# Experts' rows fetched by tile through a table of tokens, in place of rows scattered into the tiles' slots; two DMA entries of layer 1 exchanged

## The chip, the cores and the metric

The kernel runs on one core of one Trainium2 chip. The metric is the device time of one execution in microseconds (us). The five engines of the core are TensorE (PE; its weight loads are PEld), VectorE (DVE), ScalarE (ACT), GpSimd (POOL) and SyncE (SP). SyncE issues the hardware-queued DMAs; GpSimd issues the indirect ones, whose rows are named by a table of indices, through a queue of its own. All engines run their own instruction streams and wait for each other on semaphores.

## The reference

Four stages act on x of 8 x 512 tokens by 256 (B, S, D), each added to x: cross-attention to a context, a mixture of experts, a second cross-attention, and a gated network with weights and activations rounded to fp4 in blocks of 16. What the change touches is the mixture of experts:

```python
logits = z @ router_w + router_b                  # z: the normalised x; E = 8 experts
top_vals, top_idx = top_k(logits, 2)              # each token goes to 2 of the 8
gating = softmax(where(keep, logits, -1e30))
h = relu(z @ w1[e] + b1[e])                       # hidden size 1024
y = h @ w2[e] + b2[e]
out = sum over e of gating[:, e] * y[e]
```

All products are in float32; the kernel makes each from a high and a low half of both operands (three matmuls), so that each weight is split into a `hi` and a `lo` tensor.

## The kernel before, in words

The program runs five stages after each other: attention of layer 0 (to 508 us), `moe_route` with the fp4 weights (to 622 us), `moe_experts` (to 1173 us), attention of layer 1 (to about 1697 us), and the fp4 network.

**Routing.** VectorE finds each token's two experts and counts, with TensorE, the place of each of the 8192 (token, choice) pairs: pairs of one expert fill tiles of 256 slots, 39 tiles at most (`SLOT_TILES`), each tile of one expert. `slot` (L1476) is that place. SyncE fills a DRAM table `z_rows` of 39 x 256 rows of 258 numbers (the normalised row, its token, its gate) with rows that stand for nothing (L1403, two DMAs of 5.0 MB), and stores x into the sum `x_sum` (L1406). VectorE also quantizes the first of three fp4 weight matrices here; the block ends when all of it is done. The next block, `Fp4Weights.halves`, quantizes the other two on VectorE, turns them on TensorE, makes high halves on ScalarE and low halves on VectorE (L922), and stores them (`kept`, L909). GpSimd meanwhile issues 32 of 64 indirect DMAs (`scatter_rows`, L1320), each of 128 rows into their slots of `z_rows`, and the other 32 at the start of `moe_experts`.

**Experts.** Tile i's weights come as w1 and w2 of 1 MB each (L1662, L1666). ScalarE copies them in 8 pieces to `w_hi` (L1763), VectorE (even pieces, L1811) and GpSimd (odd pieces, L1717) subtract for `w_lo`. TensorE runs, for 8 blocks c of the hidden size, `first_product(i, c)` and `second_product`, four blocks behind; in the sixth block it turns the next tile's rows (`turn(i + 1)`, L1870), which ScalarE and VectorE split. The rows z of a tile are loaded by SyncE two tiles ahead (`load_tokens`, L1683, into one of two buffers), after the buffer was turned and after GpSimd has kept that tile's token and gate columns (`keep`, L1725, L1726). GpSimd adds the result rows of tile i - 1 to `x_sum` with two indirect DMAs (`add_rows`, L1734) between its second and third low piece; its `keep` waits until these have landed. SyncE's order for a tile is b1, z, w1, w2, b2, each behind its own waits, and each holds up what follows.

**Attention** (lines 350 to 700) works on 8 images in turn, from orders written out by hand (`ORDERS`, one for each layer, one text for each engine). In SyncE's text `ST g` loads the stacked rows of queries and keys of a group g of heads (L402, four DMAs), and `IM g` writes group g's row of maxima, which VectorE makes with `RMT g` (L570), into the query operand (L410, two DMAs); a mark ' names the next image. TensorE's `S g` (L664) needs both of its group.

Of the kernel before, what the change touches and what calls it, by code (L numbers as in the profile page):

```python
# [202 lines left out]
def ordered(text):  # L203

    items = []
    for word in text.split():
# [63 lines left out]
        ST1' IM3 SPK1' SPQ1' IM0' ST2' ST3' IM1' SPK0'' SPQ0'' CL''' ST0'' IM2'""",  # L270
# [556 lines left out]
class Fp4Weights:  # L827
# [67 lines left out]
    def halves(self, beside):  # L895

        nc, banks, groups = self.nc, self.banks, self.groups

        def shaped(bank, n, like):
            flat = bank[:, :, :].rearrange("p a b -> p (a b)")[:, 0:n]  # L900
            return flat.rearrange("p (a b) -> p a b", b=P) if len(like.shape) == 3 else flat

        with nc.Block() as block:
            @block.sync
            def _(sp):
                for m in range(3):
                    sp.wait_ge(self.lo_made, max(n for n, g in enumerate(groups) if g[0] == m) + 1)
                    for part in (2 * m, 2 * m + 1):
                        sp.dma_start(self.kept[part], self.parts[part][:, :, :].bitcast(F32)).then_inc(self.stored, 16)  # L909
                sp.wait_ge(self.stored, 16 * len(self.parts))  # L910

            @block.gpsimd
            def _(pool):
                beside(pool)

            @block.vector
            def _(dve):
                self.quantize(dve, 1)
                self.quantize(dve, 2)
                for n, (_, _, hi, lo, width) in enumerate(groups):  # L920
                    dve.wait_ge(self.hi_made, n + 1)
                    nc.vector.tensor_tensor(lo, shaped(banks[n % 2], width, lo), hi.bitcast(F32),  # L922
                                            ALU.subtract).then_inc(self.lo_made, 1)

            @block.tensor
            def _(pe):
                for n, (m, sources, _, _, _) in enumerate(groups):
                    pe.wait_ge(self.quantized, m + 1)
                    if n >= 2:
                        pe.wait_ge(self.lo_made, n - 1)  # L930
                    for j, src in enumerate(sources):
                        last = nc.tensor.transpose(banks[n % 2][:, j, :], src, self.ident)
                    last.then_inc(self.turned, 1)

            @block.scalar
            def _(act):
                for n, (_, _, hi, _, width) in enumerate(groups):
                    act.wait_ge(self.turned, n + 1)
                    nc.scalar.activation(hi, shaped(banks[n % 2], width, hi), ACT.Copy).then_inc(self.hi_made, 1)
# [355 lines left out]
SLOTS = SLOT_TILES * SLOT_TOKENS  # L1295

ZW = D + 2
# [8 lines left out]
BESIDE_FP4 = 32  # L1306
HALF_NT = NT // 2


def scatter_rows(nc, pool, z_rows, routed, c):  # L1310


    z, slot, second_gate, regated, scattered = routed
    half, first_of_half = c // HALF_NT, c % HALF_NT == 0
    if half >= TOPK and first_of_half:
        ts = slice(c - NT, c - NT + HALF_NT)
        pool.wait_ge(scattered[half - TOPK], 16 * HALF_NT)
        nc.gpsimd.tensor_copy(z[:, ts, D + 1], second_gate[:, ts]).then_inc(regated, 1)
        pool.wait_ge(regated, half - TOPK + 1)
    nc.gpsimd.indirect_dma_start(z_rows, bass.IndirectOffsetOnAxis(ap=slot[:, c:c + 1], axis=0),  # L1320
                                 z[:, c % NT, :], None).then_inc(scattered[half], 16)


def moe_route(nc, stats, x_sb, ident, shift, rstd, route_in, routed, z_rows, x_sum, tile_expert, fp4_in,
              fp4_kept):
# [3 lines left out]
    with ExitStack() as ctx:  # L1329
# [6 lines left out]
        nowhere = sb("nowhere", [P, ST, ZW])  # L1336
# [5 lines left out]
        z, slot, second_gate, regated, scattered = routed  # L1342
# [14 lines left out]
        slot_f = sb("slot_f", [P, TOPK * NT])  # L1357
        past = sb("past", [P, SLOT_TILES, E - 1])
# [23 lines left out]
        x_kept = sem("x_kept")  # L1382
        nowhere_made = sem("nowhere_made")
        filled = sem("filled")
        chain_sem = sem("chain")
        loads = 5
        first_gate = z[:, :, D + 1]
# [3 lines left out]
        with nc.Block() as block:  # L1391
            @block.sync
            def _(sp):
# [6 lines left out]
                sp.wait_ge(nowhere_made, 2)  # L1400
                rows = z_rows.rearrange("(i t p) w -> t p i w", t=ST, p=P)
                for t in range(ST):
                    sp.dma_start(rows[t], nowhere[:, t, :].unsqueeze(1).broadcast_to([P, SLOT_TILES, ZW])  # L1403
                                 ).then_inc(filled, 16)
                for b in range(B):
                    sp.dma_start(x_sum[b * S:(b + 1) * S, :].rearrange("(t p) d -> p t d", p=P),  # L1406
                                 x_sb[:, b * TB:(b + 1) * TB, :]).then_inc(x_kept, 16)

            @block.gpsimd
            def _(pool):  # L1410
                nc.gpsimd.memset(nowhere[:, :, :], 0.0).then_inc(nowhere_made, 1)
                pool.wait_ge(nowhere_made, 1)
                nc.gpsimd.iota(nowhere[:, :, D], [[P, ST]], base=B * S, channel_multiplier=1,
                               allow_small_or_imprecise_dtypes=True).then_inc(nowhere_made, 1)
                nc.gpsimd.memset(ones[:, :], 1.0).then_inc(ones_ready, 1)
                nc.gpsimd.iota(z[:, :, D], [[P, NT]], base=0, channel_multiplier=1,
                               allow_small_or_imprecise_dtypes=True)

            @block.vector
            def _(dve):  # L1420
# [48 lines left out]

                dve.wait_ge(ranked, 1)  # L1470
# [5 lines left out]
                v.tensor_copy(slot[:, :], slot_f[:, :])  # L1476
# [8 lines left out]
                dve.wait_ge(gap_exp_ready, 1)  # L1485
                chain.then(v.tensor_scalar(total_exp[:, :], gap_exp[:, :], 1.0, None, ALU.add))
                chain.then(v.reciprocal(first_gate, total_exp[:, :]))
                v.tensor_tensor(second_gate[:, :], first_gate, gap_exp[:, :], ALU.mult)

            @block.scalar  # L1490
            def _(act):
# [17 lines left out]
                nc.scalar.activation(gap_exp[:, :], gap[:, :], ACT.Exp).then_inc(gap_exp_ready, 1)  # L1509

# [52 lines left out]

        def scatter(pool):
            pool.wait_ge(filled, 16 * ST)
            for c in range(BESIDE_FP4):
                scatter_rows(nc, pool, z_rows, routed, c)
            pool.wait_ge(x_kept, 16 * B)

        fp4.halves(scatter)  # L1570


def moe_experts(nc, ident, tile_expert, routed, weights, z_rows, x_sum):
# [4 lines left out]
    with ExitStack() as ctx:  # L1578
# [13 lines left out]
        z = ring("z", [P, ST, ZW])  # L1592
        token, gate = ring("token", [P, ST], U32), ring("gate", [P, ST])
# [60 lines left out]
        def _(sp):  # L1654
# [31 lines left out]
            def body(i, half, r, first, last):  # L1686
# [3 lines left out]
                if ahead:  # L1690
                    load_tokens(i + AHEAD, r)
                    load_weights(i + AHEAD, r)
# [6 lines left out]
            for scattered in routed[4]:  # L1699
                sp.wait_ge(scattered, 16 * HALF_NT)  # L1700
# [326 lines left out]
```

## Time and profile before

| | |
|---|---|
| median of 3 runs | 1961.04 us (1957.1 to 1971.72) |
| the profiled execution | 1968.41 us, its span 1966.6 us |
| granted clock of TensorE, mean | 0.911 of full speed |
| busy: PE, DVE, ACT, POOL | 1679.5, 1562.6, 1193.0, 777.9 us |
| the experts' block begins | 622.4 us |
| span of attention 0; routing and weights; experts; attention 1; network | 508; 114; 551; 524; 270 us |

The profile is of one execution. Its views are the page (busy time, costliest groups), the timeline of an engine, the waits, the times of DMAs from issue to landing, and sums by window. A DMA's landing is counted from the start of its issue. In a row, `x8` is a count, and what stands in brackets is idle time before the instruction and what ended it. Times in a text without a window are from the start of the span.

### The profile page before, as it was taken

The numbers are of one execution on the slowest core, as the hardware profiler recorded it, in microseconds if no ns is written. First come the engines' busy times: TensorE is split into PE (matmuls) and PEld (weight loads), VectorE is DVE, ScalarE is ACT, GpSimd is POOL, SyncE is SP. The second block draws the span as 40 slices with busy tenths as digits, with TensorE's granted clock in tenths as the row PEclk, the third lists the DMA queues.
The fourth block names the chain that finished last, engine by engine and source line by source line (L and its number), as shares of the span: only waits on it lengthen the run. The fifth ranks groups of instructions, "written<-read, shape, count | busy, mean of one in ns | idle before, by whom it ended". The sixth has DMA issues, their size and how long they took to land. (4 is left out here: it accounts for less than half of the span.)

```text
span 1966.6 us, 32727 instructions
## 1 busy us (share of the span) xinstructions
PE 1679.5 (85%) x11222; PEld 1167.0 (59%) x11222; DVE 1562.6 (79%) x2646; ACT 1193.0 (61%) x1784; POOL 777.9 (40%) x606
## 2 busy tenths in 40 slices
PE   2999999999721399999999954999999999599997
PEld 1444444444311399999999952444444443399997
DVE  5788888887663289999999956878877888489995
ACT  2587777767301277777777732767767676455653
POOL 4223222310037577777777752111211210145553
PEclk8799999999855699999999986789989999799998
DMA  6443434440586477777777735444443462000000
GB/s 197 123 127 117 124 110 126 135 114 18 144 225 226 161 225 222 219 218 224 220 217 216 218 88 176 120 123 120 118 98 109 106 179 66 33 6 22 16 21 22
DMA packets 180292, 262.94 MB, mean 134 GB/s; under 512 B 19424, under 2 KB 115168, under 8 KB 180192
## 3 DMA queue, kind: packets, MB, share of 16 engines
q1 hardware_dynamic: 165312, 240.07, 42.5%
q0 software_dynamic: 14304, 18.69, 4.6%
q10 hardware_dynamic: 576, 2.88, 0.5%
q8 instruction: 59, 0.97, 0.2%
q14 instruction: 41, 0.34, 0.1%
HBM read 168.90 MB, written 92.16 MB: 133 GB/s over the span
## 5 line engine op out<-in xcount | busy, mean ns | idle before, releaser
L563 DVE TENSOR_REDUCE mx_l<-side_bank_l 128x1 f32<-128x512 f32 x1024 | 645.3, 682 | 108.9 <-PE side_bank_l L673 102.8
L486 ACT ACTIVATE probs_l<-s_bank_l 128x1024 f32<-128x1024 f32 x512 | 504.8, 1023 | 159.0 <-PE s_bank_l L664 146.8
L673 PE MATMUL side_bank_l<-ks_l,qs_l 48*128 48x512 f32 x1024 | 383.9, 476 | 33.9 <-DMA ks_l<-rowsK_l 26.0
L673 PEld LDWEIGHTS side_bank_l<-ks_l,qs_l 48*128 48x128 f32 x1024 | 171.3, 197 | 292.4 <-DVE mx_l L563 151.1
L664 PE MATMUL s_bank_l<-qs_l,ks_l 49*128 49x512 f32 x1024 | 322.7, 455 | 17.6 <-DMA qs_l<-mrow_l 14.1
L683 PE MATMUL side_bank_l<-probs_l,v_ones_l 128*32 128x512 f32 x2048 | 281.0, 625 | 0.6 <-DVE x_sb L590 0.6
L1717 POOL TENSOR_TENSOR e_w_lo<-e_w_raw,e_w_hi 128x512 fp32r<-128x512 f32 x152 | 226.5, 1639 | 16.3 <-ACT e_w_hi L1763 14.3
L1811 DVE TENSOR_TENSOR e_w_lo<-e_w_raw,e_w_hi 128x512 fp32r<-128x512 f32 x160 | 202.8, 1271 | 25.8 <-ACT e_w_hi L1763 25.8
L1763 ACT ACTIVATE e_w_hi<-e_w_raw 128x512 fp32r<-128x512 f32 x312 | 193.6, 622 | 30.7 <-DMA e_w_raw<-w_dram 30.3
L1775 ACT ACTIVATE e_h_bank<-e_h_bank,e_b 128x256 f32<-128x256 f32 x312 | 139.0, 445 | 111.3 <-PE e_h_bank L1862 110.8
L1860 PE MATMUL e_h_bank<-e_zT_hi,e_w_hi 128*128 128x256 f32 x624 | 179.4, 287 | 2.2 <-DVE e_zT_lo L1816 1.5
L1860 PE MATMUL e_y_bank<-e_w_hi,e_h_hi 128*128 128x256 f32 x624 | 179.8, 288 | 0.0
L1862 PE MATMUL e_h_bank<-e_zT_hi,e_w_lo 128*128 128x256 f32 x624 | 177.7, 285 | 0.0
L1861 PE MATMUL e_h_bank<-e_zT_lo,e_w_hi 128*128 128x256 f32 x624 | 177.7, 285 | 0.0
L664 PEld LDWEIGHTS s_bank_l<-qs_l,ks_l 49*128 49x128 f32 x1024 | 141.1, 193 | 60.0 <-ACT probs_l L486 27.3
L1861 PE MATMUL e_y_bank<-e_w_lo,e_h_hi 128*128 128x256 f32 x624 | 176.6, 283 | 0.0
L1862 PE MATMUL e_y_bank<-e_w_hi,e_h_lo 128*128 128x256 f32 x624 | 176.4, 283 | 0.0
L1734 POOL DMA_INDIRECT x_sum<-e_y,e_token x78 | 126.3, 1619 | 31.9 <-DVE e_y L1824 14.6
L1832 DVE CAST e_h_hi<-e_h_bank 128x512 fp32r<-128x512 f32 x156 | 106.7, 684 | 36.5 <-ACT e_h_bank L1775 35.6
L1860 PEld LDWEIGHTS e_h_bank<-e_zT_hi,e_w_hi 128*128 128x128 f32 x624 | 120.9, 194 | 4.0 <-issue 1.9
L1861 PEld LDWEIGHTS e_h_bank<-e_zT_lo,e_w_hi 128*128 128x128 f32 x624 | 121.0, 194 | 0.0
L1862 PEld LDWEIGHTS e_h_bank<-e_zT_hi,e_w_lo 128*128 128x128 f32 x624 | 120.9, 194 | 0.0
(238 smaller groups left out, 3458.6 us busy)
## 6 DMA issues: line engine op xcount, KB each, us to landing
e_w_raw<-w_dram SPq DMA_DIRECT2D x78, 1024.0 KB, 7.9
qs_l<-rowsQ_l SPq DMA_DIRECT2D x128, 192.0 KB, 3.7
ks_l<-rowsK_l SPq DMA_DIRECT2D x128, 192.0 KB, 4.6
rowsK_l<-k_hi_l SPq DMA_DIRECT2D x64, 256.0 KB
rowsQ_l<-q_hi_l SPq DMA_DIRECT2D x64, 256.0 KB
z_rows<-r_nowhere SPq DMA_DIRECT2D x2, 5031.0 KB, 40.2
e_z<-z_rows SPq DMA_DIRECT2D x39, 258.0 KB, 2.7
rowsK_l<-k_lo_l SPq DMA_DIRECT2D x32, 256.0 KB
```

Of the source, the lines that this page charges most:

```text
L486: nc.scalar.activation(probs[:, kt, 2 * pl:2 * pl + 2, :], s_bank[u % 2][:, :, :], ACT.Exp, scale=SCALE).then_inc(over("E"), 1)
L563: nc.vector.tensor_reduce(mx[:, g, at:at + 1], bank_of["X", (g, j), b][:, :], AX_X, ALU.max).then_inc(over("RX"), 1)
L664: done = nc.tensor.matmul(s_bank[u % 2][:, half, :], ks[rows_of, 2 * g + pl, kt * P:(kt + 1) * P], qs[rows_of, 2 * g + pl, :], start=True, ...
L673: nc.tensor.matmul(bank_for(b, "X", g, j)[:, :], qs[rows_of, 2 * g + pl, t * P:(t + 1) * P], ks[rows_of, 2 * g + pl, :], start=True, stop= ...
L683: done = nc.tensor.matmul(o_bank[32 * h:32 * h + 32, :], v_ones[:, kt, HG * g + h, :], probs[:, kt, h, :], start=kt == 0, stop=kt == TB - 1)
L1717: nc.gpsimd.tensor_tensor(pieces(w1_lo[r], w2_lo[r], s), pieces(w1_raw[r], w2_raw[r], s), pieces(w1_hi[r], w2_hi[r], s).bitcast(F32), ALU. ...
L1763: nc.scalar.activation(pieces(w1_hi[r], w2_hi[r], s), pieces(w1_raw[r], w2_raw[r], s), ACT.Copy).then_inc(w1_high if s < PIECES else w2_hi ...
L1775: nc.scalar.activation(h_bank_of(c), h_bank_of(c), ACT.Relu, bias=b1[r][:, c:c + 1]).then_inc(h_made, 1)
L1811: nc.vector.tensor_tensor(pieces(w1_lo[r], w2_lo[r], s), pieces(w1_raw[r], w2_raw[r], s), pieces(w1_hi[r], w2_hi[r], s).bitcast(F32), ALU. ...
L1860: nc.tensor.matmul(out, hi_w, hi_x, start=start, stop=False)
L1861: nc.tensor.matmul(out, hi_w, lo_x, start=False, stop=False)
L1862: return nc.tensor.matmul(out, lo_w, hi_x, start=False, stop=stop)
```

## The change

After the change `moe_route` is one block. SyncE stores the normalised rows, in the order of the tokens, to a DRAM table `z_table` of 4096 rows and 256 rows of zeros. VectorE computes from each place its half tile (`subtile`, 0 to 77) and its row in it. In 8 pieces of 8 x 128 pairs VectorE makes one-hot rows for half tile (`told`) and row (`row_hot`), ScalarE and GpSimd scale copies of `told` by gate and by token, and TensorE multiplies and sums: what results is, for each row of each half tile, its token and its gate (`token_of`, `gate_of`, both 128 x 78, in SBUF). The second quantization stands between the fourth and fifth piece, the third after the eighth. In the experts' loop GpSimd gathers each tile's rows with two indirect DMAs at the end of its body, two tiles ahead; SyncE loads no rows, and neither the scatters nor the waits of `keep` and `load_tokens` are left. GpSimd's loop is written out tile by tile. In layer 1's order for SyncE `IM2'` stands ahead of `ST0''`.

```diff
-        ST1' IM3 SPK1' SPQ1' IM0' ST2' ST3' IM1' SPK0'' SPQ0'' CL''' ST0'' IM2'""",
+        ST1' IM3 SPK1' SPQ1' IM0' ST2' ST3' IM1' SPK0'' SPQ0'' CL''' IM2' ST0''""",
...
-                sp.wait_ge(nowhere_made, 2)
-                rows = z_rows.rearrange("(i t p) w -> t p i w", t=ST, p=P)
-                for t in range(ST):
-                    sp.dma_start(rows[t], nowhere[:, t, :].unsqueeze(1).broadcast_to([P, SLOT_TILES, ZW])
-                                 ).then_inc(filled, 16)
+                sp.wait_ge(nowhere_made, 1)
+                sp.dma_start(z_table[B * S:, :].rearrange("(t p) d -> p t d", p=P),
+                             nowhere[:, :, :]).then_inc(z_kept, 16)
+                for b in range(B):
+                    sp.wait_ge(z_ready, (b + 1) * TB)
+                    sp.dma_start(z_table[b * S:(b + 1) * S, :].rearrange("(t p) d -> p t d", p=P),
+                                 z[:, b * TB:(b + 1) * TB, :]).then_inc(z_kept, 16)
...
+                fp4.store(sp)
+                sp.wait_ge(z_kept, 16 * (B + 1))
+                sp.wait_ge(x_kept, 16 * B)
...
+                pool.wait_ge(placed, 1)
+                for n, (cs, at) in enumerate(pieces):
+                    pool.wait_ge(gates_told, n + 1)
+                    nc.gpsimd.tensor_tensor(told[:, at, 0, :], told[:, at, 0, :],
+                                            token_id[:, cs].unsqueeze(2).broadcast_to([P, EACH, SUBTILES]),
+                                            ALU.mult).then_inc(tokens_told, 1)
...
+                for n, (cs, at) in enumerate(pieces):
+                    if n == len(pieces) // 2:
+                        fp4.quantize(dve, 1)
+                    reached(dve, inverted, n + 1 - len(pieces) // 2)
+                    v.tensor_tensor(told[:, at, 0, :],
+                                    count_up[:, 0:SUBTILES].unsqueeze(1).broadcast_to([P, EACH, SUBTILES]),
+                                    subtile[:, cs].unsqueeze(2).broadcast_to([P, EACH, SUBTILES]),
+                                    ALU.is_equal).then_inc(subtile_hot, 1)
+                    v.tensor_tensor(row_hot[:, at, :], count_up[:, :].unsqueeze(1).broadcast_to([P, EACH, P]),
+                                    row[:, cs].unsqueeze(2).broadcast_to([P, EACH, P]),
+                                    ALU.is_equal).then_inc(row_hot_made, 1)
...
+                fp4.quantize(dve, 2)
+                dve.wait_ge(inverted, len(pieces))
+                chain.then(v.tensor_tensor(token_f[:, :], places[:, 0, :],
+                                           nowhere_id[:, :, :].rearrange("p i j -> p (i j)"), ALU.add))
+                v.tensor_copy(token[:, :], token_f[:, :])
+                v.tensor_copy(gate[:, :], places[:, 1, :])
+                fp4.low_halves(dve)
...
+                    for a in range(at.start, at.stop):
+                        last = nc.tensor.matmul(places, row_hot[:, a, :], told[:, a, :, :],
+                                                start=(n, a) == (0, 0), stop=(n, a) == (len(pieces) - 1, NT - 1))
+                    last.then_inc(inverted, 1)
+                fp4.turn(pe)
...
-            def load_tokens(i, r):
-                reached(sp, z_turned, i - 1)
-                reached(sp, kept, i - 1)
...
-            def keep(i, half, r):
-
-                pool.wait_ge(z_load[r], half * 16 + 16)
+            def gather(i, r):
+                reached(pool, z_turned, i - 1)
+                pool.sem_inc(past_wait, 1)
+                for j in range(ST):
+                    n = ST * i + j
+                    nc.gpsimd.indirect_dma_start(z[r][:, j, :], None, z_table,
+                                                 bass.IndirectOffsetOnAxis(ap=token_of[:, n:n + 1], axis=0)
+                                                 ).then_inc(z_load[r], 16)
...
                 if not last:
-                    reached(pool, added, i * ST * 16)
-                    keep(i + 1, half + r, 1 - r)
-
-            for c in range(BESIDE_FP4, TOPK * NT):
-                scatter_rows(nc, pool, z_rows, routed, c)
-            keep(0, 0, 0)
-            over_tiles(pool, body)
+                    keep(i + 1, 1 - r)
+                if i + AHEAD < SLOT_TILES:
+                    gather(i + AHEAD, r)
+
+            for i in range(AHEAD):
+                gather(i, i)
+            keep(0, 0)
+            for i in range(SLOT_TILES):
+                body(i, i // 2, i % 2, i == 0, i == SLOT_TILES - 1)
```

GpSimd's order for one tile of the experts, before:

```order
L1725 CAST e_token<-e_z 128x2
L1726 COPY e_gate<-e_z 128x2
...
L1717 TENSOR_TENSOR e_w_lo<-e_w_raw,e_w_hi 128x512
...
L1717 TENSOR_TENSOR e_w_lo<-e_w_raw,e_w_hi 128x512
...
L1734 DMA x_sum<-e_y,e_token 4352x256 x2
...
L1717 TENSOR_TENSOR e_w_lo<-e_w_raw,e_w_hi 128x512 x2
```

and now:

```order
L1752 TENSOR_TENSOR e_w_lo<-e_w_raw,e_w_hi 128x512 x2
L1774 DMA x_sum<-e_y,token_of 4352x256 x2
L1752 TENSOR_TENSOR e_w_lo<-e_w_raw,e_w_hi 128x512 x2
L1767 COPY e_gate<-gate_of 128x2
L1760 DMA e_z<-z_table,token_of 128x256 x2
```

The two gathers stand behind the last low piece; what was ahead of the first piece is one copy from a table in SBUF.

SyncE's order in attention of layer 1, before:

```order
L387 DMA c_raw_l<-context_t_dram 128x512
L402 DMA qs_l<-rowsQ_l 48x2x512 x2
L402 DMA ks_l<-rowsK_l 48x2x512 x2
L410 DMA qs_l<-mrow_l 1x8x128 x2
L402 DMA qs_l<-rowsQ_l 48x2x512 x2
```

and now:

```order
L387 DMA c_raw_l<-context_t_dram 128x512
L410 DMA qs_l<-mrow_l 1x8x128 x2
L402 DMA qs_l<-rowsQ_l 48x2x512 x2
L402 DMA ks_l<-rowsK_l 48x2x512 x2
L402 DMA qs_l<-rowsQ_l 48x2x512 x2
```

The row of maxima of group 2 goes ahead of the four loads of group 0 of the next image.

## Rows read from the trace of the kernel before

**Rows 1.** By windows, experts' loop: us, busy (x) by engine, clock, DMA, GB/s:

```profile
700.00:1144.00 444.00, 434.22 (x3563) 426.65 (x3563) 411.32 (x537) 327.68 (x677) 317.25 (x283) 1.00 0.77 218
```

**Rows 2.** Timeline, VectorE: start us, us, what, [idle <-releaser]:

```profile
556.90 0.69 DVE L1471 TENSOR_TENSOR r_place<-r_rank_bank,r_base 128x512 f32<-128x512 f32 x1
560.81 0.21 DVE L1488 TENSOR_TENSOR r_second_gate<-r_z,r_gap_exp 128x32 f32<-128x32 f32 x1
...
571.34 1.75 DVE L810 TENSOR_REDUCE w_w_amax<-w_raw_u 128x96 f32<-128x1536 f32 x1 [10.32 <-PEq L1391]
...
595.53 0.96 DVE L922 TENSOR_TENSOR w_wg_lo<-w_bank,w_wg_hi 128x512 fp32r<-128x512 f32 x2
...
608.49 1.02 DVE L922 TENSOR_TENSOR w_wd_lo<-w_bank,w_wd_hi 128x512 fp32r<-128x512 f32 x2 [1.57 <-ACT w_wd_hi L939]
```

**Rows 3.** The page's costliest groups: xcount | busy, mean ns | idle before:

```profile
L1717 POOL TENSOR_TENSOR e_w_lo<-e_w_raw,e_w_hi 128x512 fp32r<-128x512 f32 x152 | 226.5, 1639 | 16.3 <-ACT e_w_hi L1763 14.3
L1811 DVE TENSOR_TENSOR e_w_lo<-e_w_raw,e_w_hi 128x512 fp32r<-128x512 f32 x160 | 202.8, 1271 | 25.8 <-ACT e_w_hi L1763 25.8
```

**Rows 4.** Timeline of GpSimd in attention of layer 0:

```profile
500.09 2.34 POOL L437 TENSOR_TENSOR oz_lo_l<-turned_l,oz_hi_l 128x1024 fp32r<-128x1024 f32 x1 [37.52 <-DVE oz_hi_l L597]
```

**Rows 5.** DMAs issued 600 to 618 us: count, KB, median us to landing:

```profile
kept_wd_lo<-w_wd_lo SPq DMA_DIRECT2D x1, 768.0 KB, 5.6
```

**Rows 6.** Timeline of SyncE's queue, first weight load of the experts:

```profile
625.63 0.39 SPq L1662 DMA_DIRECT2D e_w_raw<-w_dram  x1
```

**Rows 7.** Timeline of VectorE, low halves of the first tile:

```profile
637.84 2.50 DVE L1811 TENSOR_TENSOR e_w_lo<-e_w_raw,e_w_hi 128x512 fp32r<-128x512 f32 x4 [1.59 <-ACT e_w_hi L1763]
```

**Rows 8.** Timeline of TensorE, first expert product:

```profile
671.37 0.55 PE L1860 MATMUL e_h_bank<-e_zT_hi,e_w_hi 128*128 128x256 f32 x1 [1.50 <-DVE e_zT_lo L1816]
```

**Rows 9.** Timeline of GpSimd, one tile of the loop:

```profile
851.12 0.19 POOL L1725 CAST e_token<-e_z 128x2 uint32<-128x2 f32 x1 [3.17 <-DMA x_sum<-e_y,e_token]
...
856.41 1.56 POOL L1734 DMA_INDIRECT x_sum<-e_y,e_token  x1 [0.30 <-issue]
```

**Rows 10.** Timeline of GpSimd, one of the 64 scatters:

```profile
624.41 0.97 POOL L1320 DMA_INDIRECT z_rows<-r_z,r_slot  x1 [0.30 <-issue]
```

**Rows 11.** Timeline of ScalarE, last high half of a tile:

```profile
857.39 0.62 ACT L1763 ACTIVATE e_w_hi<-e_w_raw 128x512 fp32r<-128x512 f32 x1
```

**Rows 12.** View of line L1870, two turns: min/median/max ns, first and last start:

```profile
L1870 PE MATMUL e_y_bank<-ident_sb,e_z x8: 272/273/300, 852.7 to 865.6; 128*128 128x128 f32 x8
```

**Rows 13.** Timeline of SyncE's queue in the same tile:

```profile
853.01 0.39 SPq L1662 DMA_DIRECT2D e_w_raw<-w_dram  x1
...
856.83 0.35 SPq L1672 DMA_DIRECT2D e_b<-b_dram  x1
```

**Rows 14.** One scatter each, issued at 628.23 and at 629.50 us:

```profile
z_rows<-r_z,r_slot POOLq DMA_INDIRECT x1, 6.4
...
z_rows<-r_z,r_slot POOLq DMA_INDIRECT x1, 5.9
```

**Rows 15.** Transfers issued from 641 to 660 us:

```profile
z_rows<-r_z,r_slot POOLq DMA_INDIRECT x16, 2.6
```

**Rows 16.** Transfer issued from 856.3 to 856.5 us:

```profile
x_sum<-e_y,e_token POOLq DMA_INDIRECT x1, 7.1
```

**Rows 17.** Timeline of VectorE, RMT of image group 2, both attention layers:

```profile
155.15 0.27 DVE L570 TENSOR_SCALAR mrow_l<-side_bank_l 16x128 fp32r<-16x128 f32 x1
...
430.80 0.27 DVE L570 TENSOR_SCALAR mrow_l<-side_bank_l 16x128 fp32r<-16x128 f32 x1
...
1308.55 0.28 DVE L570 TENSOR_SCALAR mrow_l<-side_bank_l 16x128 fp32r<-16x128 f32 x1
...
1606.28 0.28 DVE L570 TENSOR_SCALAR mrow_l<-side_bank_l 16x128 fp32r<-16x128 f32 x1
```

**Rows 18.** Waits of TensorE, layer 1's attention: us, times, longest:

```profile
PE s_bank_l L664 <- DMA qs_l<-mrow_l: 14.1, 7, 4.0
```

**Rows 19.** View by windows, after one such wait:

```profile
1316.00:1324.00 8.00, 7.61 (x29) 2.77 (x31) 3.26 (x5) 4.94 (x7) 1.04 (x2) 0.50 0.27 56
```

More of the change, by code:

```diff
@@ L893, in quantize @@
         self.chained = chain.count
[L895 to L939, printed above, removed]
@@ new lines, in bank_as, with store @@
+    def bank_as(self, n, width, like):
+        flat = self.banks[n % 2][:, :, :].rearrange("p a b -> p (a b)")[:, 0:width]
+        return flat.rearrange("p (a b) -> p a b", b=P) if len(like.shape) == 3 else flat
+    def store(self, sp):
+        for m in range(3):
+            sp.wait_ge(self.lo_made, max(n for n, g in enumerate(self.groups) if g[0] == m) + 1)
+            for part in (2 * m, 2 * m + 1):
+                sp.dma_start(self.kept[part], self.parts[part][:, :, :].bitcast(F32)).then_inc(self.stored, 16)
+        sp.wait_ge(self.stored, 16 * len(self.parts))
@@ L942, with high_halves @@
+    def high_halves(self, act):
+        for n, (_, _, hi, _, width) in enumerate(self.groups):
+            act.wait_ge(self.turned, n + 1)
+            self.nc.scalar.activation(hi, self.bank_as(n, width, hi), ACT.Copy).then_inc(self.hi_made, 1)
 PAIR = 2
@@ L1303, with moe_route @@
 WHOLE = 2.0 ** 23
[L1306 to L1324, printed above, removed]
+def moe_route(nc, stats, x_sb, ident, shift, rstd, route_in, routed, z_table, x_sum, tile_expert, fp4_in,
               fp4_kept):
@@ L1357, in moe_route @@
         slot_f = sb("slot_f", [P, TOPK * NT])
+        count_up = sb("count_up", [P, P])
+        token_id, nowhere_id = sb("token_id", [P, TOPK * NT]), sb("nowhere_id", [P, SLOT_TILES, ST])
+        gates = sb("gates", [P, TOPK * NT])
+        tile_of, in_tile, second = (sb(name, [P, TOPK * NT]) for name in ("tile_of", "in_tile", "second"))
+        subtile, row = sb("subtile", [P, TOPK * NT]), sb("row", [P, TOPK * NT])
+        row_hot = sb("row_hot", [P, NT, P])
+        told = sb("told", [P, NT, 2, SUBTILES])
+        token_f = sb("token_f", [P, SUBTILES])
         past = sb("past", [P, SLOT_TILES, E - 1])
@@ L1382, in moe_route @@
         x_kept = sem("x_kept")
+        z_kept = sem("z_kept")
         nowhere_made = sem("nowhere_made")
-        filled = sem("filled")
+        counted = sem("counted")
+        placed = sem("placed")
+        subtile_hot = sem("subtile_hot")
+        row_hot_made = sem("row_hot_made")
+        gates_told = sem("gates_told")
+        tokens_told = sem("tokens_told")
+        inverted = sem("inverted")
         chain_sem = sem("chain")
         loads = 5
-        first_gate = z[:, :, D + 1]
+        first_gate, second_gate = gates[:, 0:NT], gates[:, NT:TOPK * NT]
+        places = zT_bank[0][:, 0:2 * SUBTILES].rearrange("p (a s) -> p a s", a=2)
+        EACH = 8
+        pieces = [(slice(c, c + EACH), slice(c % NT, c % NT + EACH)) for c in range(0, TOPK * NT, EACH)]
         fp4 = Fp4Weights(nc, ctx, ident, fp4_in, fp4_kept)
@@ L1509, in _ @@
                 nc.scalar.activation(gap_exp[:, :], gap[:, :], ACT.Exp).then_inc(gap_exp_ready, 1)
+                for n, (cs, at) in enumerate(pieces):
+                    act.wait_ge(subtile_hot, n + 1)
+                    for j in range(EACH):
+                        c, a = cs.start + j, at.start + j
+                        last = nc.scalar.activation(told[:, a, 1, :], told[:, a, 0, :], ACT.Copy,
+                                                    scale=gates[:, c:c + 1])
+                    last.then_inc(gates_told, 1)
+                fp4.high_halves(act)
             @block.tensor
@@ L1562, in _, with moe_experts @@
                                  start=False, stop=True).then_inc(ranked, 1)
-        def scatter(pool):
-            pool.wait_ge(filled, 16 * ST)
-            for c in range(BESIDE_FP4):
-                scatter_rows(nc, pool, z_rows, routed, c)
-            pool.wait_ge(x_kept, 16 * B)
-        fp4.halves(scatter)
-def moe_experts(nc, ident, tile_expert, routed, weights, z_rows, x_sum):
+                for n, (_, at) in enumerate(pieces):
+                    pe.wait_ge(tokens_told, n + 1)
+                    pe.wait_ge(row_hot_made, n + 1)
+                    for a in range(at.start, at.stop):
[3 more added lines that the diff above has]
+                fp4.turn(pe)
+def moe_experts(nc, ident, tile_expert, routed, weights, z_table, x_sum):
     w1_in, b1_in, w2_in, b2_in = weights
```

93 lines of the change are left out of this document (55 added, 38 removed).

## The prediction

> **What bounds the kernel now.** I read the view by windows first, to see what each stage is held by, then the timelines of the engines that wait in it, then the times of the DMAs. In the experts' loop TensorE is busy 434 of 444 us at the full clock [rows 1], so nothing that only frees another engine shortens a tile. GpSimd executes 8 instructions in a tile's turn of its loop; 283 in 444 us make 35.4 tiles, 12.55 us each. Between attention and experts nobody is held by TensorE: VectorE waits 10.3 us for the end of the first block (DMAs), quantizes two matrices from 571.34 to 595.53, and makes low halves until 609.5 [rows 2]; then the scatters alone go on, and the first expert product runs at 671.37 [rows 8]. In attention of layer 1 the same work takes longer than in layer 0 [rows 17], and TensorE waits 14.1 us for the rows of maxima [rows 18]. So there are two places to gain in, and one, the loop, to lose in.
>
> **1. Routing: -23.9 us.** On VectorE the old route ends at 561.0, gates included [rows 2]. What follows now is one chain on VectorE:
> - 8 small operations of 64 columns in place of one cast, by L1488's 0.21 us: 1.7, to 562.7.
> - 8 pieces of one-hot comparisons, 624 and 1024 columns. A line through 0.69 us at 512 columns and 1.75 at 1536 [rows 2] gives 0.81 and 1.22 us: 16.2, to 578.9.
> - GpSimd's eight products of 624 columns run beside it. By 2.34 us for 1024 [rows 4] one takes 1.43, all 11.4. What that costs VectorE is bounded by 0 and by all 11.4. In the experts' loop VectorE's piece averages 1.27 us against 2.50 / 4 = 0.63 alone [rows 3, 7], so four lose 2.6 us to four GpSimd pieces of 1.64, 39%. I take 39% here too, being the same two engines on the same kind of operation: 4.5, to 583.4.
> - two quantizations 24.2, three small table operations 0.6, low halves 14.0 [rows 2]: to 622.2.
> - the last kept store, 0.4 us to its issue and 5.6 to land [rows 5]: 628.2; block end 0.5.
>
> The SyncE queue's first weight load came 3.2 us after the experts' block began at 622.4 [rows 6], and VectorE had the low halves at 640.34 [rows 7]. The rows of z are then not awaited any more (the first two tiles' gathers are issued when the block starts and have 12 us), leaving the split of z: 0.69 and 0.2 us, 641.2. So first product = 628.7 + 3.2 + 15.6 = 647.5 against 671.37, -23.9; the bounds of contention make it -28.4 to -17.0. Free by cover: ScalarE's gate products, TensorE's 64 matmuls, and GpSimd's product of the last piece lie beside the third quantization (12 us); if they were longer than that, the low halves would move by the excess. The z stores add 4 MB to SyncE's queue but 10 MB of fills go; at the loop's 218 GB/s [rows 1] the 8 MB left take 38 us from 535, over before the kept stores.
>
> The Trainium skill, SBUF — State Buffer, section SBUF: two separate sides, has the port pair of these two engines as an exclusive lock under which the loser waits out the whole instruction; the comparison reads two SBUF operands, and by that rule the route would be the -17.0 and the sum 6.9 us more. The loop's mean of 39% does not show every GpSimd instruction charged in full.
>
> **2. The exchange in layer 1: -22.1 us.** RMT of group 2 recurs in layer 0 every 55.13 us (five gaps, 155.15 to 430.80) and in layer 1 every 59.55 (five gaps, 1308.55 to 1606.28) [rows 17]; 5 x 4.42 = 22.1. The row of maxima now goes before four loads; TensorE's waits behind it cost 14.1 us in all [rows 18], and after one of them the granted clock stood at 0.50 for 8 us [rows 19], i.e. 1.2 in place of 2.4 GHz, which makes the loss bigger than the wait. Lower end: half of the waits' sum, 7. Upper: 26. What is late next is ST0'', by the 1.4 to 2.4 us of two more issues; its products come some 8 us after RMT2, which covers that.
>
> **3. The gathers' place: +78 us.** This is the term that decides. A tile's rows are now issued behind GpSimd's last low piece. From a turn at 852.7 [rows 12] the last high half is done at 858.01 [rows 11], +5.3; GpSimd's piece 1.64 [rows 3] and the copy 0.2 make +7.2; the gather is issued in 0.97 + 0.30 as a scatter is [rows 10], so the second starts at +8.5 and lands L later. The next turn cannot come before that: a tile takes the larger of 12.55 and 8.5 + L, and L up to 4.0 is free. What is L? The same amount, 128 rows of 1 KB by the same queue, took 2.6 us with nothing beside it [rows 15]. But SyncE has lost its waits for `kept`: its b1 goes out at +4.1 (856.83 [rows 13]), w1 about 1 us behind it at +5.2, w2 when GpSimd has made the last low piece, +7.0. So 2 MB of weights are under way exactly when the gathers start. The scatters issued 2.6 and 3.9 us after the first weight load (625.63 [rows 6]) took 6.4 and 5.9 us [rows 14]; the add issued 3.4 us after w1 (853.01 [rows 13]) took 7.1 [rows 16]. The second gather is at 3.3. I take 6.15, between the two scatters, since a gather is nearer to a scatter than to an add; ends 2.6 and 7.1. The tile is then 14.65 us, 2.1 more, times the 37 tiles gathered in the loop: 78, with ends 0 and 113.
>
> **4. GpSimd's load: 0.** Its turn is 12.55 less the 3.17 us wait and the cast (0.19) [rows 9], plus two gathers at 1.27: 11.7 us, under 12.55. If a gather costs what an add does, 1.56 + 0.30 [rows 9], it is 12.9: up to 13 us in all where the gathers land early, nothing where they don't.
>
> **Sum**, against the profiled execution of 1968.4: 1968.4 - 23.9 - 22.1 + 78 = 2000.4. That execution is 7.4 us above the median of the runs shown; in medians 1993.0. A change under 1%, 19.6 us, can't be told from none, so the marks are 1941.4 and 1980.7.
>
> **Rivals.**
> - *The gathers land in time (chance 0.30, faster).* If the weights do not hold them up, L stays at or below 4.0 and the decisive term is 0: 1968.4 - 46.0 = 1922.4, in medians 1915. For it: 2.6 us alone [rows 15], w2 is issued only 0.2 us ahead of the first gather, and w1 by itself is half of the load that the scatters met. Against it: every row beside weights [rows 14, 16]. The Trainium skill, DMA: Bandwidth & Descriptors, section Queues, rings and completion order, has each DMA engine go round between the queues packet by packet, by which a gather would wait for a packet or so of the weights and land near its time alone, with this rival's result; rows 14 and 16 speak against that rule.
> - *Half way (0.16).* L of 4.6 to 5.4: 35 us lost, about 1950.
> - *Forecast (0.32)*: L 5.7 to 6.6, 1977 to 2010.
> - *Later still (0.14).* L of 7.1 gives 2028; moreover TensorE then idles 2 to 3 us in each tile, and waits of that size in attention were followed by half clock [rows 19]. One such 8 us at 1.2 GHz in each tile would cost more than all terms here.
> - *The exchange doesn't do what the rows suggest (0.08):* 22 us more in either case, 2015 or 1937, half each.
>
> **Numbers.** Predicted 1993. The range takes in the early rival down to 1912 (its route without contention) and the late one up to 2030, leaving out the clock's case above and the early one's best below. Its own part around the forecast is 1977 to 2010. Faster by 1%: 0.30, plus 0.06 from the half-way case's edge and the exchange: 0.36. Slower: 0.32 less its low edge, 0.14, 0.04: 0.47. Within: 0.17.
>
> **What would show it.** Step 1: first expert product near 647 and VectorE's comparisons near 0.8 and 1.2 us, longer where GpSimd works. Step 2: RMT of group 2 every 55 us in layer 1, no wait for the row of maxima. Step 3: turns 14.6 us apart, TensorE waiting at the turn for the load of z, gathers landing 6 us after issue, w1 at +5. If the turns stand 12.5 us apart and the gathers take about 3 us, the forecast is wrong at L, and the early rival holds; if GpSimd never waits and the tile is 13, step 4 was.

## The result, and the profile after

| | before | after the change |
|---|---|---|
| median | 1959.07 us (4 runs, 1948.15 to 1971.72) | 2044.4 us (4 runs, 2040.45 to 2047.87) |
| ratio | | 1.0433, 95% interval 1.0366 to 1.0499 |
| span of the profiled execution | 1966.6 us | 2043.7 us |
| first expert product [rows 8] | 671.37 us | 648.12 us |
| first expert product to the last tile's add | 491.7 us | 630.1 us |
| from turn to turn in the experts, mean of 38 | 12.40 us | 16.27 us |
| first to last of layer 1's 32 RMT [rows 17] | 443.7 us | 407.7 us |

The change made the kernel slower by 4.3%; 1993 had been predicted, and the range ended at 2030. Routing and layer 1 became shorter, as forecast. The experts lost 138 us where 78 had been forecast.

The timeline of TensorE has the first expert product (start, us, engine and line, [idle before]):

```profile
648.12 0.55 PE L1902 MATMUL e_h_bank<-e_zT_hi,e_w_hi 128*128 128x256 f32 x1 [9.22 <-DVE e_zT_lo L1858]
```

It comes 23.3 us earlier than [rows 8]. In the experts' loop, TensorE's turn of the next tile, three times in a row:

```profile
903.73 0.66 PE L1912 MATMUL e_y_bank<-ident_sb,e_z 128*128 128x128 f32 x4 [2.48 <-DMA e_z<-z_table,token_of]
...
919.75 0.66 PE L1912 MATMUL e_y_bank<-ident_sb,e_z 128*128 128x128 f32 x4 [2.47 <-DMA e_z<-z_table,token_of]
...
934.48 0.66 PE L1912 MATMUL e_y_bank<-ident_sb,e_z 128*128 128x128 f32 x4 [2.71 <-DMA e_z<-z_table,token_of]
```

16.0 and 14.7 us apart, against 12.4, and each ends a wait for the rows of z. The view of TensorE's waits has their sum (us in total, times, longest; the longest stands before the very first turn):

```profile
PE e_y_bank L1912 <- DMA e_z<-z_table,token_of: 126.8, 37, 13.5
```

GpSimd's timeline behind the first of these turns (903.73), with the last low piece, the copy and the two gathers, and of the next one (919.75) the last piece and the second gather:

```profile
910.66 1.78 POOL L1752 TENSOR_TENSOR e_w_lo<-e_w_raw,e_w_hi 128x512 fp32r<-128x512 f32 x1 [3.18 <-ACT e_w_hi L1805]
912.40 0.17 POOL L1767 COPY e_gate<-gate_of 128x2 f32<-128x2 f32 x1
912.73 1.03 POOL L1760 DMA_INDIRECT e_z<-z_table,token_of  x1 [0.16 <-issue]
914.07 1.01 POOL L1760 DMA_INDIRECT e_z<-z_table,token_of  x1 [0.30 <-issue]
...
925.15 1.78 POOL L1752 TENSOR_TENSOR e_w_lo<-e_w_raw,e_w_hi 128x512 fp32r<-128x512 f32 x1 [1.64 <-ACT e_w_hi L1805]
...
928.55 1.01 POOL L1760 DMA_INDIRECT e_z<-z_table,token_of  x1 [0.30 <-issue]
```

The second gather starts 10.34 us after the turn in the first case and 8.80 in the second. The landing of the one at 914.07, and with it SyncE's queue in that tile, which points to why it takes so long (e7 tests it):

```profile
e_z<-z_table,token_of POOLq DMA_INDIRECT x1, 5.6
```

```profile
909.41 0.35 SPq L1718 DMA_DIRECT2D e_b<-b_dram  x1
910.74 0.39 SPq L1708 DMA_DIRECT2D e_w_raw<-w_dram  x1
912.59 0.38 SPq L1712 DMA_DIRECT2D e_w_raw<-w_dram  x1
```

b1 at +5.7, w1 at +7.0, w2 at +8.9: the weights go out just ahead of the gathers. Last, two windows of the same 2 us behind a turn (columns as in [rows 1]): in the tile that took 16.0 us, and in the one that took 14.7:

```profile
905.00:907.00 2.00, 2.00 (x11) 2.00 (x11) 1.29 (x2) 1.15 (x4) 1.87 (x2) 0.51 0.69 89
921.00:923.00 2.00, 2.00 (x19) 2.00 (x19) 1.29 (x2) 1.56 (x4) 1.88 (x2) 1.00 0.63 71
```

0.51 against 1.00: TensorE ran at 1.2 GHz behind the wait in the first, at 2.4 in the second, and made 11 matmuls instead of 19 in 2 us.

### The profile page after: what moved, and what is told of

Read it like the earlier page. It is cut to its first block and busy times, and to the rows that moved or that the text cites. A ratio compares the mean times of both kernels' runs of the same rounds, so it can differ in the third digit from the quotient of the medians.

```text
span 2043.7 us, 32639 instructions
## 1 busy us (share of the span) xinstructions
PE 1715.9 (84%) x11350; PEld 1218.5 (60%) x11350; DVE 1515.8 (74%) x2672; ACT 1207.6 (59%) x1848; POOL 817.0 (40%) x590
## 5 line engine op out<-in xcount | busy, mean ns | idle before, releaser
L673 PE MATMUL side_bank_l<-ks_l,qs_l 48*128 48x512 f32 x1024 | 375.6, 469 | 37.1 <-DMA ks_l<-rowsK_l 29.3
L683 PE MATMUL side_bank_l<-probs_l,v_ones_l 128*32 128x512 f32 x2048 | 271.0, 604 | 0.6 <-DVE x_sb L590 0.6
L1902 PE MATMUL e_y_bank<-e_w_hi,e_h_hi 128*128 128x256 f32 x624 | 188.5, 302 | 0.0
L1903 PE MATMUL e_h_bank<-e_zT_lo,e_w_hi 128*128 128x256 f32 x624 | 186.5, 299 | 0.0
L1903 PE MATMUL e_y_bank<-e_w_lo,e_h_hi 128*128 128x256 f32 x624 | 185.4, 297 | 0.0
L1774 POOL DMA_INDIRECT x_sum<-e_y,token_of x78 | 124.6, 1597 | 38.3 <-issue 35.1
L1912 PE MATMUL e_y_bank<-ident_sb,e_z 128*128 128x128 f32 x156 | 29.6, 320 | 126.8 <-DMA e_z<-z_table,token_of 126.8
L1853 DVE TENSOR_TENSOR e_w_lo<-e_w_raw,e_w_hi 128x512 fp32r<-128x512 f32 x160 | 123.6, 775 | 16.8 <-ACT e_w_hi L1805 16.8
L1902 PEld LDWEIGHTS e_h_bank<-e_zT_hi,e_w_hi 128*128 128x128 f32 x624 | 128.5, 206 | 9.7 <-issue 9.6
L1903 PEld LDWEIGHTS e_h_bank<-e_zT_lo,e_w_hi 128*128 128x128 f32 x624 | 128.4, 206 | 0.0
```

What stands on the lines that cost most here:

```text
L673: nc.tensor.matmul(bank_for(b, "X", g, j)[:, :], qs[rows_of, 2 * g + pl, t * P:(t + 1) * P], ks[rows_of, 2 * g + pl, :], start=True, stop= ...
L683: done = nc.tensor.matmul(o_bank[32 * h:32 * h + 32, :], v_ones[:, kt, HG * g + h, :], probs[:, kt, h, :], start=kt == 0, stop=kt == TB - 1)
L1774: nc.gpsimd.indirect_dma_start(x_sum, bass.IndirectOffsetOnAxis(ap=token_of[:, ST * i + j:ST * i + j + 1], axis=0), y[r][:, j, :], None, c ...
L1902: nc.tensor.matmul(out, hi_w, hi_x, start=start, stop=False)
L1903: nc.tensor.matmul(out, hi_w, lo_x, start=False, stop=False)
```

## The experiments

All times are medians; each ratio is to the kernel before, run on the same chip in the same job.

**e1, the gathers at the start of GpSimd's body.**

```diff
             def body(i, half, r, first, last):
+                if i + AHEAD < SLOT_TILES:
+                    gather(i + AHEAD, r)
                 for s in range(1, 2 * PIECES, 2):
...
                     keep(i + 1, 1 - r)
-                if i + AHEAD < SLOT_TILES:
-                    gather(i + AHEAD, r)
```

> The changed kernel with the two gathers at the start of GpSimd's body for a tile, ahead of its four low pieces, in place of behind them; nothing else. Theory (place): a tile takes the larger of about 12.4 us and the time from a turn to the landing of the gather issued behind it; issued some 10 us earlier it lands long before the turn, so the turns stand 12.3 to 12.8 us apart, TensorE does not wait for the rows of z, and the time falls by 38 x 3.5 to 3.9 us, to 1900 to 1915 us. Rival (load): gathers beside weights and GpSimd's fuller turn hold up the tile wherever they stand; the tile stays above 14 us, over 1965 us.

1908.03 us, ratio 0.9726 (0.9702 to 0.9751); run again in e11: 1907.56. The turns stand 12.4 us apart, and TensorE's waits for z are gone. The loop by windows:

```profile
700.00:1100.00 400.00, 387.75 (x3233) 382.03 (x3232) 395.51 (x485) 297.08 (x614) 368.38 (x292) 1.00 0.82 223
```

TensorE is busy 388 of 400 us at the full clock, as in [rows 1]. So the whole loss of the experts is in where the gathers stand in the program, and load is not the reason: the same instructions and the same bytes, 136 us less.

What the edit changes is the lead, and not the point of the turn at which the gathers go out. The start of one body follows the end of the one before, so GpSimd's order is the same as in the changed kernel, low pieces, copy, gathers, low pieces; only each pair of gathers now fetches rows for one tile further on. SyncE's second weight load, GpSimd's two gathers, and TensorE's next two turns in e1:

```profile
899.24 0.38 SPq L1712 DMA_DIRECT2D e_w_raw<-w_dram  x1
899.40 1.03 POOL L1760 DMA_INDIRECT e_z<-z_table,token_of  x1 [0.16 <-issue]
900.73 1.26 POOL L1760 DMA_INDIRECT e_z<-z_table,token_of  x1 [0.30 <-issue]
903.39 0.63 PE L1912 MATMUL e_y_bank<-ident_sb,e_z 128*128 128x128 f32 x4 [0.40 <-DVE e_y L1866]
915.79 0.63 PE L1912 MATMUL e_y_bank<-ident_sb,e_z 128*128 128x128 f32 x4 [0.38 <-DVE e_y L1866]
```

The gathers still go out right behind the weights, but their rows are turned at 915.79 and not at 903.39: 15.1 us after the second gather's issue (mean of 35 tiles, 15.0 to 15.3), against 6.4 in the changed kernel (5.4 to 8.0). How long they take to land here the trace doesn't say; within 15 us nobody waits for it.

**e2 and e3, the exchange undone in the changed kernel, and made alone in the kernel before.**

```diff
-... CL''' IM2' ST0''"""
+... CL''' ST0'' IM2'"""
```

> The changed kernel with the old order of the two DMA entries of layer 1. Theory (the exchange is worth what the two traces differ by after the experts, some 36 to 40 us): 2080 to 2085 us. Prediction's term: 22 us, 2066. Rival (it does nothing, and layer 1 ran shorter for another reason, such as the experts' end or the clock): 2044 us.

> The kernel before with the exchange alone. Theory: 1959 less 36 to 40, about 1921 us; prediction's term: 1937; rival (it does nothing by itself): 1959 us. The recurrence of RMT of group 2 in layer 1 near 54 us against 59.6.

e2: 2084.4 us, ratio 1.0614 (1.0596 to 1.0632). e3: 1942.74 us, ratio 0.9883 (0.9862 to 0.9904), against 1.0 of the kernel before, so 23 us (21 in the medians). e2 lies 40 us above the changed kernel in the medians and 36 by the two ratios, inside what the theory gave. Both directions agree in sign and not in size, and the theory's 36 us was missed by e3.

**e10 and e11, the same pair on the undisturbed kernel of e1.**

> e1 (gathers at the start of GpSimd's body) with the old order of the two DMA entries of layer 1, beside e1 itself in e11, to size the exchange where no wait for rows disturbs the experts. From e3 alone the exchange is worth 21 us in the medians, from e2 40, from the traces before and after 36 (the 32 RMT from first to last: 443.7 and 407.7 us). If it is worth the 32 RMT's difference: 36 us above e11; if e3 has it: 21 to 23; if what e2 lost belongs to the disturbed kernel: under 25.

> e1 again, as the partner of e10: 1908 us within 0.4 per cent.

e10: 1926.3 us, ratio 0.9772 (0.972 to 0.9823); e11: 1907.56 us, ratio 0.9678 (0.9633 to 0.9724). The exchange is worth 19 us here, the last of the three cases. The first to the last RMT takes 443.7, 425.8 and 436.4 us in the three traces with the old order (before, e2, e10) and 407.7 to 415.8 in the ten with the new one: means of 435.3 and 410.6, 25 us. The traces of before and after stand at the far ends of these, so some 11 of their 36 us are one execution's luck on either side. Why e2 lost 36 to 40 us in its medians, while its trace is only 18 us longer from RMT to RMT than that of the changed kernel, is open.

**e4, the weight loads behind the gathers' issue.**

```diff
                                                  ).then_inc(z_load[r], 16)
+                pool.sem_inc(asked, 1)
...
                 if ahead:
+                    reached(sp, asked, i + 2)
                     load_weights(i + AHEAD, r)
```

> The changed kernel, gathers in their place at the end of GpSimd's body, but SyncE issues a tile's two weight loads only once those gathers are issued. Theory (the landing is long because 2 MB of weights are in the queues ahead of it): the gathers land in 3 us, the tile is 12.4 to 13 us (or TensorE begins to wait for weights, which it has about 3 us in hand for), 1900 to 1935 us. Rival (the place alone decides, the landing is the same): 2044 us. Rival (the weights become late): the gather's wait goes and ScalarE waits for e_w_raw, above 1960.

2036.98 us, ratio 1.0365 (1.0345 to 1.0384). Neither theory was tested, since the loads went out with the gathers and not behind them. SyncE's queue, then GpSimd's:

```profile
903.34 0.39 SPq L1709 DMA_DIRECT2D e_w_raw<-w_dram  x1
903.89 0.38 SPq L1713 DMA_DIRECT2D e_w_raw<-w_dram  x1
```

```profile
903.40 1.03 POOL L1762 DMA_INDIRECT e_z<-z_table,token_of  x1 [0.15 <-issue]
904.73 1.01 POOL L1762 DMA_INDIRECT e_z<-z_table,token_of  x1 [0.30 <-issue]
```

The semaphore was raised while the first gather had not started to be issued. The rows took 5.8 and 6.0 us to land.

**e7, the weight loads once the gathers have landed.**

```diff
                 if ahead:
+                    sp.wait_ge(z_load[1 - r], (half + r + 1) * 16 * ST)
                     load_weights(i + AHEAD, r)
```

> The changed kernel, gathers at the end of GpSimd's body, but SyncE issues a tile's two weight loads only once the next tile's gathers have landed. In e4 the semaphore was raised ahead of the gathers and both loads went out with them (903.34 and 903.89 beside 903.40 and 904.73), so nothing was told apart. Theory (landing is long because weights are under way): the gathers take 2.6 to 3.3 us, the next turn comes 8.8 + 3 = 11.8 us after the last at the earliest, TensorE does not wait for z and the clock stays up; the weights then go out at +11.8 and are needed from +17.9 (w1, 5.3 to land): tile 12.4 to 13.5 us, 1900 to 1950 us. Rival (the gather of rows in the order of a table takes 5.5 to 6 us by itself): 2040 us. Rival (weights too late): ScalarE waits for e_w_raw, tile above 14.

1907.42 us, ratio 0.9702 (0.9678 to 0.9725). The gathers are where the change put them. Two weight loads in SyncE's queue, and the landing of the two gathers issued from 920 to 922 us:

```profile
913.15 0.39 SPq L1708 DMA_DIRECT2D e_w_raw<-w_dram  x1
913.72 0.38 SPq L1712 DMA_DIRECT2D e_w_raw<-w_dram  x1
```

```profile
e_z<-z_table,token_of POOLq DMA_INDIRECT x2, 3.2
```

3.2 us here; over 35 tiles of the loop the first and the second gather land after 3.6 and 3.1 us on average, against 6.0 and 6.3 in the changed kernel. The turns stand 12.4 us apart, and TensorE's waits for z are 12.2 us in 33 turns. The loop by windows:

```profile
700.00:1100.00 400.00, 388.26 (x3232) 381.46 (x3231) 382.95 (x487) 296.71 (x613) 368.60 (x291) 1.00 0.76 221
```

The short lead of the gathers and the weights ahead of them are thus both needed for the loss; without either it goes. This settles L: it is long because of the weights. The changed kernel's own trace agrees: the two gathers for the last tile (1251.60 and 1252.94), beside which no weights are loaded any more, landed in 2.8 and 2.6 us.

**e5, useless work in TensorE's wait.**

```diff
+                for n in range(20):
+                    nc.tensor.matmul(zT_bank(r)[:, n % KD, :], w1_hi[1 - r][:, 0, 0:P], zT_hi[1 - r][:, 0, :],
+                                     start=True, stop=True)
                 pe.wait_ge(z_load[r], (half + 1) * 16 * ST)
```

In the kernel that was run TensorE's other two waits at a turn, for `z_split` and `y_made`, stand ahead of the filler, and the first turn has none.

> The changed kernel with 20 products of 128x256 without use, written to the bank that the turn overwrites, ahead of TensorE's wait for the rows of z: 2.4 us of work at the full clock in a wait that is 3.4 us on average. Theory (the wait itself costs 38 x 2 us, and the half clock after it another 1.6 us or more per tile): work added makes it faster, since the clock stays up: tiles 14.4 to 14.9 us, 1975 to 1995 us. Rival (the half clock costs nothing because the chain is through ScalarE and GpSimd): 2044 us; if the filler is too long, more.

2020.81 us, ratio 1.0283 (1.0217 to 1.035), 24 us less than the changed kernel, with 760 matmuls more. The loop by windows:

```profile
700.00:1100.00 400.00, 374.45 (x3068) 365.23 (x3067) 245.22 (x382) 236.05 (x487) 292.84 (x230) 1.00 0.63 174
```

The clock is 1.00 where the changed kernel's was 0.91. In 34 of 35 tiles the second gather starts 8.7 to 8.9 us after the turn; in the changed kernel it does in 10 of 35, in 22 it is 10.2 to 10.4 and in 3 above 11.3, mean 9.98. So the half clock lengthens the way from turn to gather by 1.5 us in most tiles, and the sign is that of the theory. The tile is 15.6 us and not 14.4 to 14.9: from the second gather's issue to the next turn it takes 6.73 us, against 6.37 without the filler. Nearly all of that is the landing, 6.67 us on average against 6.32; the useless products end after the rows have landed in 3 of 35 tiles only, by 0.2 to 0.3 us. Why the landing is longer here is not shown; landings scatter by 0.7 us in both kernels. So of the 40 us that the way to the gather got shorter, 24 are left in the time.

**e6 and e8, both gathers or one of them behind the adds.**

```diff
                     if s == 3 and not first:
                         add_rows(i - 1, 1 - r)
+                    if s == 3 and i + AHEAD < SLOT_TILES:
+                        gather(i + AHEAD, r)
```

> The changed kernel with the gathers behind the adds of the tile before, between GpSimd's second and third low piece. Theory (place): issued some 4 us after the turn, landed 11 us after it, under 12.4: as fast as with the gathers first, within 10 us of it. Rival (every us of delay counts in proportion): half way between the two, about 1975 us.

> As e6, but only one of the two gathers stands behind the adds; the other is at the start of GpSimd's body. In e6 GpSimd ran four low pieces back to back and one low piece of VectorE took 4.9 us beside them. Theory (VectorE's piece waits as long as GpSimd's pieces follow each other without a DMA between them): now never more than two in a row, no VectorE piece above 3.2 us, tile 12.4 us, 1905 to 1920 us. Rival (it is the gather in the middle that delays the low halves of w2 whatever stands beside them): tile 13.5 us or more, above 1950 us.

e6: 2013.09 us, ratio 1.0252 (1.019 to 1.0315). e8: 1998.63 us, ratio 1.017 (1.0142 to 1.0197). The theory failed in both; e8's rival, above 1950 us, came true. TensorE doesn't wait for z in either; it waits for `e_y`, since a turn writes into the bank that VectorE's output must have left. GpSimd's and VectorE's timelines in e6:

```profile
903.81 2.54 POOL L1752 TENSOR_TENSOR e_w_lo<-e_w_raw,e_w_hi 128x512 fp32r<-128x512 f32 x2
906.30 0.18 POOL L1767 COPY e_gate<-gate_of 128x2 f32<-128x2 f32 x1
906.45 1.28 POOL L1752 TENSOR_TENSOR e_w_lo<-e_w_raw,e_w_hi 128x512 fp32r<-128x512 f32 x1
908.30 1.27 POOL L1752 TENSOR_TENSOR e_w_lo<-e_w_raw,e_w_hi 128x512 fp32r<-128x512 f32 x1 [0.56 <-ACT e_w_hi L1805]
913.17 1.62 POOL L1774 DMA_INDIRECT x_sum<-e_y,token_of  x1 [3.61 <-DVE e_y L1866]
915.10 1.58 POOL L1774 DMA_INDIRECT x_sum<-e_y,token_of  x1 [0.30 <-issue]
916.98 1.03 POOL L1760 DMA_INDIRECT e_z<-z_table,token_of  x1 [0.30 <-issue]
918.32 0.97 POOL L1760 DMA_INDIRECT e_z<-z_table,token_of  x1 [0.30 <-issue]
```

```profile
903.36 4.92 DVE L1853 TENSOR_TENSOR e_w_lo<-e_w_raw,e_w_hi 128x512 fp32r<-128x512 f32 x1
...
911.46 0.87 DVE L1866 SCALAR_TENSOR_TENSOR e_y<-e_y_bank,e_gate,e_b_gated 128x256 f32<-128x256 f32 x2
...
926.93 0.86 DVE L1866 SCALAR_TENSOR_TENSOR e_y<-e_y_bank,e_gate,e_b_gated 128x256 f32<-128x256 f32 x2
```

From one `e_y` to the next, in one chain: the adds wait for it (911.46 + 0.87, start 913.17) and take 3.8 us, the gathers 2.3, then come GpSimd's low pieces; VectorE's own low piece, 0.68 us alone, takes 4.9 (903.36 to 908.28): it ends when three of GpSimd's have, as the fourth begins (908.30), and behind it come the h halves and the next `e_y`. That is 15.5 us (911.46 to 926.93), TensorE's tile. In e1 the gathers are not in this chain. In e8, with never more than two pieces in a row, a piece of VectorE's still takes up to 3.56 us and the tiles 15.4 or 14.2 us, so the row of pieces is not the reason alone; the gather between `e_y` and the low pieces is left as the other, which is argued and not shown. How much of the 2 to 3 us is the gather's own time, how much VectorE's blocked piece, and how much the lower clock (0.94 and 0.95 in the loop, from 700 to 1100 us) was not told apart.

**e9, no product by the token on GpSimd** (the token part of the table is left out; all rows come from the zeros).

> The changed kernel without GpSimd's product of the one-hot table by the token (all rows then come from the rows of zeros; the token part of the table is left out). Only the routing stage is read: theory (39 per cent of GpSimd's time is charged to VectorE, 4.5 us): the eight pieces of comparisons take 16.2 us in all in place of 21 and the first expert product comes 4 to 5 us earlier, near 643.5 us. Rival (the long comparisons are slow for another reason): 648.

One run (2054.61 us), in which only the routing is read: first expert product at 640.19, not 643.5. Of the 7.9 us against 648.12, 1.1 were there before the comparisons began (563.27 against 564.36). VectorE's comparisons:

```profile
563.27 0.81 DVE L1498 TENSOR_TENSOR r_told<-r_count_up,r_subtile 128x624 f32<-128x624 f32 x1
563.99 1.22 DVE L1502 TENSOR_TENSOR r_row_hot<-r_count_up,r_row 128x1024 f32<-128x1024 f32 x1
...
566.98 0.81 DVE L1498 TENSOR_TENSOR r_told<-r_count_up,r_subtile 128x624 f32<-128x624 f32 x1
567.70 1.22 DVE L1502 TENSOR_TENSOR r_row_hot<-r_count_up,r_row 128x1024 f32<-128x1024 f32 x1
```

A piece comes every 1.855 us, eight in 14.8. Beside GpSimd's products, in the changed kernel:

```profile
564.36 0.81 DVE L1504 TENSOR_TENSOR r_told<-r_count_up,r_subtile 128x624 f32<-128x624 f32 x1
565.09 1.22 DVE L1508 TENSOR_TENSOR r_row_hot<-r_count_up,r_row 128x1024 f32<-128x1024 f32 x1
...
568.08 1.84 DVE L1504 TENSOR_TENSOR r_told<-r_count_up,r_subtile 128x624 f32<-128x624 f32 x1
569.84 2.25 DVE L1508 TENSOR_TENSOR r_row_hot<-r_count_up,r_row 128x1024 f32<-128x1024 f32 x1
```

```profile
567.47 1.78 POOL L1420 TENSOR_TENSOR r_told<-r_told,r_token_id 128x624 f32<-128x624 f32 x1 [53.57 <-ACT r_told L1551]
569.40 1.60 POOL L1420 TENSOR_TENSOR r_told<-r_told,r_token_id 128x624 f32<-128x624 f32 x1
```

the same operations take 1.84 and 2.25 us, and the eight take 21.06 (564.36 to 574.89 and 586.97 to 597.50).

## Why the prediction was wrong

- **Routing, forecast -23.9, measured -23.3.** Right. Its parts were off against each other: eight pieces without contention take 14.8 us and not 16.2, as the starts overlap, and the contention is 6.2 us and not 4.5; the first weight load left SyncE at 634.42 us and not at 631.9, but from there to the first product it took 13.7 us and not 15.6. That the sum came out within 1 us is thus in part luck. GpSimd's product at 567.47 ended at 569.25, and the comparison that had started at 568.08 ended at 569.92, 0.67 us later: it looks as if it ran only then. Operation by operation this agrees with the Trainium skill, SBUF — State Buffer, section SBUF: two separate sides, by which the later of the two waits the other out. As a charge of all 11.4 us, which gave -17.0, it was too much: three of the eight comparisons of a half were lengthened; the others met no product, or, like the one at 572.00, had started before it.
- **Exchange, forecast -22.1, measured -19 to -25** (e10 and e11; the traces' means; e3 lies between, e2 alone outside with 36 to 40). Right, with its reason: in the trace after, no wait for the row of maxima is left [rows 18]. The delay of `ST0''`, forecast as covered, is not so in full: TensorE waits 3.0 us in all, five times, for `ks_l`, against 0.2 before. RMT of group 2 recurs every 53.98 us (five gaps):

```profile
1416.34 0.28 DVE L570 TENSOR_SCALAR mrow_l<-side_bank_l 16x128 fp32r<-16x128 f32 x1
...
1686.24 0.28 DVE L570 TENSOR_SCALAR mrow_l<-side_bank_l 16x128 fp32r<-16x128 f32 x1
```

- **The gathers' place, forecast +78, measured +138 from the first product to the last add, and +147 by the turns, 7 of it between the first two turns, as the very first comes early now that nothing holds its rows up.** The mechanism was the forecast one: TensorE waits at the turn for rows that are issued last, only 6.4 us ahead of the turn that needs them, and land late because of the weights (e1, e7). The failed step is the term's size. It was 8.5 + 6.15 = 14.65 us a tile; measured, 9.98 + 6.37 = 16.35 (35 tiles of the loop). L was right: 6.32 us from issue to landing on average, 5.3 to 8.0 between tiles. At the full clock the first part was nearly right too: 8.8. What was missing is the half clock behind TensorE's own wait, 1.5 us in 22 of 35 tiles and 2.6 in 3, 1.18 a tile or 41 us (e5 takes it out, and 24 us come off the time). The price stood in the prediction, among the rivals, as a case outside the range; but a wait of 2 us or more in each tile is what the forecast itself said, and rows 19 had shown what follows such a wait. It belonged into the sum. The second error is the base: 12.55 us a tile from a count of instructions, where the turns behind the first give 12.45; 0.10 x 35 is 4 us. Together (1.48 + 0.22 + 0.10) x 35 = 63 of the 69 us between 147 and 78; the rest is in the first and the last turns.
- **GpSimd's load, forecast 0.** Right: in e1 it takes all its work in 12.4 us. That its loop is now written out tile by tile was not run by itself; e1's tile is no longer than that of the kernel before.
- **The early rival** (chance 0.30) is what e7 and e1 make of the kernel, 1907, 8 us below the 1915 worked out for it. It failed at what rows 14 and 16 had said: the first gather, 2 us behind w1, landed like the second. The Trainium skill's rule in DMA: Bandwidth & Descriptors, section Queues, rings and completion order, engines going round between queues by packets, did not give a gather its time alone: 5.6 us beside the weights, 3.2 without. What in the queues makes the difference no run here shows.

With the gathers one tile further ahead, or the weights held back, the same change is a gain of 2.7 to 3.2%.

## What to carry to other kernels

For a transfer that a compute engine waits for, count the time from its issue to that wait, beside the large loads that go out with it. "Two tiles ahead" was an index and not a lead: behind the last low piece it left 6.4 us, and one tile more, at the same point of the turn, 15.1. Removing a wait from another queue can move its loads right in front of the small one. When a forecast puts a new wait on TensorE in every turn of a loop, price the half clock behind it as part of the same term. The fix costs nothing to look for: issue one tile earlier, or hold the large loads until the small one has landed. To put the issue somewhere earlier in the same turn can cost elsewhere (e6, e8).

## What the runs showed of the hardware that was not expected

- A semaphore that stands behind two indirect DMAs in GpSimd's program was raised before they were issued: SyncE's load left at 903.34, the gather ahead of the semaphore started at 903.40 (e4). Here such a semaphore ordered nothing; a wait for the landing did (e7).
- VectorE's subtraction of two operands in SBUF, 0.68 us alone, took 4.92 us beside three of GpSimd's subtractions in a row (e6), and 2.48 beside a pair (e7, 917.60), while its casts and its operations from PSUM kept their 0.68 to 0.69 us.
- Work added to TensorE, which kept its clock at 1.00 in place of 0.91, made the kernel faster by 24 us (e5).
